# A batched triangular solve on VectorE: long rows in two parts, columns evicted in groups of four

### Which function is being tuned?

```python
def step(S, inp):
    qi, ki, vi, bi = inp
    kk = jnp.einsum('bhid,bhjd->bhij', ki, ki)
    T = eye + jnp.where(strict, bi[..., :, None] * kk, 0.0)
    rhs = bi[..., None] * (vi - jnp.einsum('bhcd,bhde->bhce', ki, S))
    U = jax.scipy.linalg.solve_triangular(T, rhs, lower=True)
    ...
    O = jnp.einsum('bhcd,bhde->bhce', qi, S) + jnp.einsum('bhij,bhje->bhie', jnp.where(incl, qk, 0.0), U)
    S_new = S + jnp.einsum('bhcd,bhce->bhde', ki, U)
    return (S_new, O)
```

### What does the change do?

For a row i over 8 the product and the reduce are each made in two instructions, one for columns l below 8 (all j from 0) and one for columns from 8 on (j from 8 on); the quarter with l from 8 on and j below 8, whose entries of `Xi` are zero, is left out. The two products of a row lie in separate parts of `prod`, so that both multiplies come before both reduces. TensorE turns four columns as soon as their rows are done, for both halves of the heads, and ScalarE evicts them in that order.

```diff
     per = 2
+    HALF = CH // 2
...
-        prod = p.sb("prod", [P, NH * CH * CH])
+        prod = p.sb("prod", [P, NH * HALF * (CH + HALF)])
+
+        def rows_done(i):
+
+            return i if i <= HALF else 2 * i - HALF
+
...
-            pe.wait_ge(s_row, CH - 1)
             pe.wait_ge(s_lc, CH // per)
-            for h in range(2):
-                for a in range(CH // 4):
+            for a in range(CH // 4):
+                pe.wait_ge(s_row, rows_done(4 * a + 3))
+                for h in range(2):
                     for x in range(4):
...
-            for h in range(2):
-                for a in range(CH // 4):
-                    act.wait_ge(s_u, h * 4 + a + 1)
+            for a in range(CH // 4):
+                for h in range(2):
+                    act.wait_ge(s_u, 2 * a + h + 1)
...
             for i in range(1, CH):
-                pr = prod[:, 0:NH * i * i].rearrange("p (h l j) -> p h l j", h=NH, l=i)
+                parts = [slice(0, min(i, HALF))] + ([slice(HALF, i)] if i > HALF else [])
+                at = [0, NH * HALF * CH]
                 v.wait_ge(s_lc, i // per + 1)
                 if i > 1:
-                    v.wait_ge(s_row, i - 1)
-                v.tensor_tensor(pr, bcast(Lc[:, i, :, 0:i], 2, i), Xi[:, :, 0:i, 0:i], ALU.mult).then_inc(s_pr, 1)
-                v.wait_ge(s_pr, i)
-                v.tensor_reduce(Xi[:, :, 0:i, i], pr, AXX, ALU.add, negate=True).then_inc(s_row, 1)
+                    v.wait_ge(s_row, rows_done(i - 1))
+                prs = []
+                for part, o in zip(parts, at):
+                    l, j = part.stop - part.start, i - part.start
+                    pr = prod[:, o:o + NH * l * j].rearrange("p (h l j) -> p h l j", h=NH, l=l)
+                    v.tensor_tensor(pr, bcast(Lc[:, i, :, part.start:i], 2, l), Xi[:, :, part, part.start:i], ALU.mult).then_inc(s_pr, 1)
+                    prs.append(pr)
+                for n, (part, pr) in enumerate(zip(parts, prs)):
+                    v.wait_ge(s_pr, rows_done(i - 1) + n + 1)
+                    v.tensor_reduce(Xi[:, :, part, i], pr, AXX, ALU.add, negate=True).then_inc(s_row, 1)
```

### Where does the old version spend its time?

The page is one execution under the profiler, slowest core; times in us unless marked ns, Lnnn a source line. Parts: engine busy times, 40 slices in busy tenths (PEclk is TensorE's granted clock), DMA queues, the critical chain, the costliest instruction groups (busy, mean ns, idle before and its releaser), DMA issues. The chain is left out here.

```text
span 1235.3 us, 31752 instructions
## 1 busy us (share of the span) xinstructions
PE 981.4 (79%) x12696; PEld 767.2 (62%) x12697; DVE 602.0 (49%) x1275; ACT 407.0 (33%) x742; POOL 149.8 (12%) x145
## 2 busy tenths in 40 slices
PE   7847605778638999999579999999651699999997
PEld 4637605667635777777437777777651567777775
DVE  4654495997562222232254444433385344444443
ACT  3433405876101111111032222222240355545552
POOL 0100001443302111111231111000030000000000
PEclk9975856999658999999889999999955799999999
DMA  2111100000681111111110000000020000000000
GB/s 60 39 15 18 21 0 2 0 0 1 197 239 29 35 32 36 34 32 37 33 33 13 14 13 13 0 0 1 7 69 33 4 1 7 8 7 6 7 8 13
DMA packets 46373, 34.51 MB, mean 28 GB/s; under 512 B 30961, under 2 KB 41441, under 8 KB 45969
## 3 DMA queue, kind: packets, MB, share of 16 engines
q1 hardware_dynamic: 42402, 25.27, 7.6%
q0 software_dynamic: 3920, 8.56, 2.5%
HBM read 25.26 MB, written 6.98 MB: 26 GB/s over the span
## 5 line engine op out<-in xcount | busy, mean ns | idle before, releaser
L1000 PE MATMUL et_pH<-ffn_wf,et_xT 96*128 x312 | 113.3, 507 | 3.8 <-DVE et_xT L1040 0.6
L1772 PE MATMUL mx_pF<-mx_yC,all_w 97*128 97x256 f32 x384 | 97.8, 403 | 1.4 <-ACT mx_yC L1686 0.8
L1229 PE MATMUL dc_pY<-dc_yk,dc_sm 128*128 128x192 f32 x576 | 95.7, 327 | 0.5 <-DVE dc_sm L1295 0.5
L978 ACT ACTIVATE et_hid<-et_pH 128x768 f32<-128x768 f32 x39 | 31.6, 811 | 195.7 <-PE et_pH L1000 195.7
L1987 DVE TENSOR_REDUCE mx_nmz<-mx_pS 128x8 f32<-128x2048 f32 x24 | 55.0, 2293 | 83.5 <-PE mx_pS L1817 83.4
L1229 PEld LDWEIGHTS dc_pY<-dc_yk,dc_sm 128*128 128x128 f32 x576 | 93.4, 190 | 3.6 <-issue 2.9
L1048 DVE COPY et_ys<-et_pO 128x192 f32<-128x192 f32 x39 | 13.9, 357 | 153.1 <-PE et_pO L1017 153.1
L1772 PEld LDWEIGHTS mx_pF<-mx_yC,all_w 97*128 97x128 f32 x384 | 73.2, 198 | 23.8 <-issue 8.8
L1017 PEld LDWEIGHTS et_pO<-ffn_wp,et_hT 128*128 128x128 f32 x468 | 78.2, 190 | 11.4 <-issue 1.4
L1000 PEld LDWEIGHTS et_pH<-ffn_wf,et_xT 96*128 96x128 f32 x312 | 57.1, 193 | 45.1 <-issue 14.9
L1017 PE MATMUL et_pO<-ffn_wp,et_hT 128*128 x468 | 82.6, 326 | 1.1 <-DVE et_hT L1045 1.1
(11 more groups left out here) (298 smaller groups left out, 1862.8 us busy)
## 6 DMA issues: line engine op xcount, KB each, us to landing
ffn_wf<-in_wf SPq DMA_DIRECT2D x8, 576.0 KB, 17.0
ffn_wp<-in_wp SPq DMA_DIRECT2D x8, 576.0 KB, 19.1
outputs_by_expert<-et_ys SPq DMA_DIRECT2D x39, 96.0 KB, 1.6
conv_wd<-in_wd SPq DMA_DIRECT2D x1, 1728.0 KB
dp_xs<-in_x SPq DMA_DIRECT2D x8, 192.0 KB, 2.4
delta_V<-delta_Vt SPq DMA_DIRECT2D x96, 16.0 KB
tokens<-re_tn POOLq DMA_DIRECT2D x8, 192.0 KB, 7.7
out<-mx_yo SPq DMA_DIRECT2D x8, 192.0 KB, 2.1
```

Source lines behind the costliest of these rows:

```text
L1000: last = pe.matmul(pH[:, a, 0:HW], xT[x][:, h, :], f["wf"][:, h, ds(e, 1), a * HW:(a + 1) * HW].rearrange("p e c -> p (e c)"), start=h == ...
L1229: last = pe.matmul(y3[:, t, :], sm[:, q, t * P:(t + 1) * P], yk[:, q % 2, (q // 2) * C:(q // 2 + 1) * C], start=q == 0, stop=q == NK - 1)
L1772: last = pe.matmul(bank[:, a, :], w1[:, h, col + a * P:col + (a + 1) * P], yC[x][:, h, :], start=h == 0, stop=h == 1)
```

### How long did it take before?

| what | value |
|---|---|
| measured time, median of 3 | 1236.63 us |
| profiled execution: its time, its span | 1236.92 us, 1235.3 us |
| mean granted TensorE clock over the span | 0.886 of full speed |
| VectorE's first and last instruction of `delta_solve` | start at 149.09 us, end at 188.56 us |
| ScalarE's evictions behind them | 189.74 to 196.80 us |
| first instruction of `delta_scan` | 197.51 us |
| TensorE, VectorE, ScalarE busy over the span | 79%, 49%, 33% |

### Did it help?

Change in run time: -0.86%.

The changed kernel took 1226.32 us, the median of 11 runs (1223.36 to 1231.34), against 1237.21 us for the kernel before, the median of as many runs. The ratio is 0.9914, with a 95% interval of 0.9896 to 0.9933; of 1237.21 us that is 10.6 us less (8.3 to 12.9).

A forecast was written before the change was run, and what follows sets the result against it. The prediction took the triangular solve's VectorE row chain, then transposes and evictions, as the bound: 1236.6 − 3.2 (rows) − 5.3 (tail) = 1228.1 us, put at 1228.5, range 1225.0 to 1232.5; chance of over 0.5% faster 0.74.

The forecast's parts named there:

- the solve stands alone on the chain: Triangular solve, 149 to 197 us: nothing else runs beside it, so its loss or gain should reach the kernel's end.
- The tail: Behind the solve's last row: six of eight ScalarE evictions, 0.88 us each, leave the chain, −5.3 us.
- The elements left out: Solve rows 9 to 15 on VectorE: 2688 fewer elements each in multiply and reduce, 5.6 us less in all.
- The 14 added VectorE instructions: Solve rows on VectorE: 14 more instructions at 0.17 us each, all on the chain, some 2.4 us more.
- The strongest way to the other side: Scan: without transposes ahead, clock stays low two steps more, about 2.3 us each, giving 1232.7 us; within 0.5% had chance 0.23.
- The small allowance for gain given back in later stages: Stages after the solve: may give back a little, so the forecast was put at 1228.5 instead of 1228.1 us.

### Why was the prediction right in direction and range, and where a step missed?

The forecast was 1228.5 us with a range of 1225.0 to 1232.5; measured were 1226.32 us, 0.9914 of the kernel before (0.9896 to 0.9933). The range was wide enough to hold one term that was wrong by 2.3 us. The main cause of the gain is that two stretches of the triangular solve, each on a chain beside which nothing else runs, became shorter: the rows that VectorE forms by 5.51 us, since it leaves out 2 x 2688 elements of zeros in each partition, and the tail between the last row and the scan by 5.19 us, since six of ScalarE's eight evictions moved under the rows. Together that is 10.70 us in the traces, against 10.6 us in the times. With the split rows alone the rows took 33.96 us, as in the changed kernel; with the early columns alone the tail took 3.75 us, against 3.76 in the changed kernel.

- **That the solve stands alone on the chain, so that its loss reaches the end: right.** No DMA and no other stage ran beside it in the trace, and the time moved by what the stretch lost.
- **The tail, forecast at −5.3 us: right, −5.19 us.** Two evictions (1.86 us for both) are left behind the last row, where eight took 7.06 us. Evictions and transposes under the rows cost VectorE nothing: with the old rows and early columns the rows took 39.48 us against 39.47.
- **The elements left out, forecast at −5.6 us: right.** When the two parts were kept but the zero quarter was computed again, the rows took 39.51 us, 5.55 us more than with it left out; the forecast had 5.6.
- **The 14 added VectorE instructions, forecast at +2.4 us: the step that missed.** They were priced at 0.17 us each, the duration of the smallest instruction. Measured, they cost 0.04 us in all: that kernel with both parts and all elements took 39.51 us for its rows, the kernel before 39.47. So the rows were forecast at −3.2 us and lost 5.51. A duration on the timeline is not what an instruction adds. In a row of the changed kernel the second multiply does not need the first, the first reduce does not need the second multiply, and the second reduce does not need the first; each of these starts 0.06 to 0.09 us before the one ahead of it has ended (in the last row, 0.08, 0.08 and 0.09 us), and the gap of 0.03 us between a multiply and the reduce that needs it disappears. In the kernel that kept all elements the four instructions of the last row last 6.23 us added up, the two of the kernel before 5.94: three overlaps and a gap saved, 0.29 us, pay for those 0.30. When each reduce was put right behind its own multiply, so that each reduce waits for the instruction just ahead of it, the very same instructions took 35.67 us in place of 33.96, 0.24 us for each of the seven rows.
- **The strongest way to the other side, a scan that keeps the low clock for two steps more: did not come.** The scan took 105.66 us against 106.25. In both kernels the granted clock was 0.50 (1.2 GHz) when its passes, TensorE's matmuls, began. Before, the 5.8 us of transposes had raised it to 1.00 (2.4 GHz) at 193 us, but it had fallen again by 201 us, after 6.6 us without a pass: there was no higher clock to lose. The forecast's price for this case, 4.6 us for two steps at the low clock, is not borne out either: over the whole scan the changed kernel was granted less, 0.85 against 0.89, and its TensorE was busy 2.3 us longer, yet the scan was not longer. What sets the length of the scan was not followed up.
- **The small allowance for gain given back in later stages: not seen.** Against the sum's 1228.1 us the kernel was 1.8 us faster: the mis-sized term is worth 2.3 us, and the kernel before came out 0.6 us over the 1236.6 us that the sum started from.

Windows for the point on the clock: stretch, busy us and instructions of TensorE, its weight loads, VectorE, ScalarE and GpSimd, granted clock third from the end. First the whole scan in the kernel before, then in the changed kernel; then the start of the scan in the changed kernel:

```profile
197.51:303.76 106.25, 79.24 (x5632) 73.29 (x5632) 94.89 (x116) 78.81 (x208) 40.02 (x16) 0.89 0.00 1
```

```profile
186.24:291.90 105.66, 81.55 (x5632) 75.76 (x5632) 94.44 (x116) 78.72 (x208) 39.30 (x16) 0.85 0.00 0
```

```profile
190.00:192.00 2.00, 2.00 (x115) 1.95 (x112) 1.75 (x4) 0.00 (x0) 0.00 (x0) 0.50 0.03 8
...
200.00:202.00 2.00, 2.00 (x140) 2.00 (x135) 1.57 (x2) 0.33 (x2) 0.43 (x1) 0.62 0.00 0
202.00:204.00 2.00, 1.53 (x140) 1.45 (x134) 2.00 (x5) 1.97 (x6) 0.00 (x0) 1.00 0.00 0
```

The changed kernel's scan has its first pass at 189.80 us, and the clock is 0.50 until 200 us and rises within 200 to 202. In the kernel before the first pass was at 201.08 us, and the clock was 0.50 until 213 us and rose within 213 to 215 (0.89).

The mis-sized step has its counterpart in the Trainium skill, "Perfetto Trace Analysis", section "Optimizing Scalar/DVE Operations": the overhead that an instruction adds to the engine's time is about 60 ns for VectorE on SBUF, and its profiled duration holds about twice that, since the wait for the write's acknowledgement overlaps with the next instruction. The traces agree with the split and show a somewhat larger figure: 0.16 us of fixed time in the duration, of which about 0.08 us is overlapped wherever the next instruction does not wait for this one. What the engine does in the overlapped part, no run here shows.

The Trainium skill, "VectorE: DVE Perf Modes", section "Rules for kernel authors", advises to minimize the number of operations rather than semaphores. Here the measurement differs: 14 more operations cost 0.04 us, and the order that makes each reduce wait for the multiply just ahead of it, with the same number of operations, cost 1.71 us.

### What carries over to other kernels?

On a chain of small VectorE instructions, do not price an added instruction by the shortest duration in the trace. Add up the step as it will stand: the durations, less the overlap (0.08 us here) for each neighbour that does not need the one ahead, plus the gap (0.03 us here, between a multiply and its reduce) for each that does. And when a step must be split, put the independent halves side by side (both multiplies, then both reduces), so that each waits for work that is already done. Where a stage ends with turning and evicting all of its result, look which columns are final early: engines that stand idle through the stage can take all but the last group, and the tail shrinks to that one group.

### What did the runs show that had not been expected?

The rest of the program, unchanged in every variant, is not equally long in every execution: from the stage behind the scan to the end it took 931.5 us in the trace of the kernel before, 929.8 in the changed one, 937.0 with the split rows alone and 937.1 with the early columns alone; the two other variants took 934.0 and 931.6 us. It is TensorE that was slower: with the split rows alone it was busy 792.8 us there, in the kernel before 787.6, for the same 5144 matmuls, while VectorE and ScalarE agree within 0.3 us. The 32 matmuls of one batch-norm sum, first in the timeline of the kernel before, then in that of the kernel with rows in parts and columns late:

```profile
882.87 5.47 PE L1348 MATMUL bn_pV<-bn_sq,bn_ones 128*128 128x192 f32 x32 [2.32 <-ACT bn_sq L1355]
```

```profile
882.83 7.15 PE L1361 MATMUL bn_pV<-bn_sq,bn_ones 128*128 128x192 f32 x32 [2.31 <-ACT bn_sq L1368]
```

The same work took 1.68 us more, at a granted clock of 0.76 in place of 1.00. With one trace of each kernel it stays open whether such differences are chance or follow from when the earlier stages end, in which case a part of a gain could be given back there. A gain of 5 us in one stage is of their size, and is read from the stage's own boundaries in the trace rather than from the time of a run.
